# LayerNorm's small operations split anew between VectorE and GpSimd, warm-up products in ten groups, and a new order of work

## What was changed

For each LayerNorm, adding epsilon to the variance and changing the sign of the mean move from GpSimd to a new VectorE step `var`; GpSimd keeps the power and the product. Two waits of `stats` and `aggr` go, and one moves to `var`. The warm-up products come in ten groups of three (30 products, before 21), six groups ahead of the first `wsum` and four just ahead of the first `gate`. ScalarE's table warm-up writes a tile of its own. All four lists of steps are in a new order; here are their first rows, and the end of VectorE's.

```diff
-KEEP = (12, 9, 4)
+KEEP = (3,) * 10
-LN_STEPS = 2
+LN_STEPS = 3
...
     "tensor": parsed("""
-        keep.0 keep.1 wsum.0.0 wsum.0.1 T.0.0 T.0.1 wsum.1.0 wsum.1.1 gate.0 gate.1 gate.2 wsum.2.0 up.0.0
-        gate.3 gate.4 up.0.1 up.0.2 up.0.3 up.0.4 T.1.0 T.1.1 up.0.5 down.0.0 down.0.1 down.0.2 up.1.0 wnorm.0.0
+        keep.0 keep.1 keep.2 keep.3 keep.4 keep.5 wsum.0.0 wsum.0.1 T.0.0 T.0.1 wsum.1.0 wsum.1.1 keep.6 keep.7
+        keep.8 keep.9 gate.0 gate.1 gate.2 gate.3 wsum.2.0 up.0.0 up.0.1 gate.4 up.0.2 T.1.0 T.1.1 up.0.3 up.0.4
+        up.0.5 down.0.0 down.0.1 down.0.2 T.2.0 T.2.1 up.1.0 up.1.1 up.1.2 up.1.3 wnorm.0.0 down.0.3 down.0.4
...
     "vector": parsed("""
-        stats.F.0 aggr.F.0 thr.0 mark.0.0 quant.0.0 mark.0.1 quant.0.1 quant.0.2 quant.0.3 quant.0.4 thr.1
-        xlo.0.0 xlo.0.1 mark.1.0 stats.F.1 quant.0.5 quant.1.0 mark.1.1 aggr.F.1 quant.1.1 quant.1.2 hid.0.0
-        thr.2 quant.1.3 quant.1.4 mark.2.0 quant.2.0 hid.0.1 hid.0.2 mark.2.1 quant.1.5 stats.F.2 hid.0.3
-        hid.0.4 aggr.F.2 stats.F.3 hid.0.5 quant.2.1 hid.1.0 winorm hid.1.1 aggr.F.3 hid.1.2 setup res.0
+        stats.F.0 aggr.F.0 var.F.0 thr.0 mark.0.0 quant.0.0 mark.0.1 quant.0.1 quant.0.2 quant.0.3 quant.0.4
+        quant.0.5 thr.1 mark.1.0 xlo.0.0 xlo.0.1 quant.1.0 mark.1.1 stats.F.1 aggr.F.1 var.F.1 quant.1.1 thr.2
+        quant.1.2 quant.1.3 quant.1.4 quant.1.5 hid.0.0 hid.0.1 stats.F.2 aggr.F.2 var.F.2 hid.0.2 mark.2.0
+        quant.2.0 stats.F.3 hid.0.3 hid.0.4 hid.0.5 aggr.F.3 var.F.3 mark.2.1 hid.1.0 hid.1.1 quant.2.1 winorm
...
-        g.3 s.2 fin.0 y.2 m.3 fin.1 stats.F.4 aggr.F.4 gate.2 t1.3 t2.3 ms.2 y.3 gate.3 fin.2 stats.F.5 xlo.4.0
-        ms.3 aggr.F.5 xlo.4.1 fin.3 stats.F.6 aggr.F.6 hid.4.0 hid.4.1 hid.4.2 hid.4.3 xlo.5.0 xlo.5.1 hid.4.4
+        t1.1 xdt.3 ms.0 y.1 t2.2 gate.1 m.2 t1.2 fin.0 g.3 ms.1 s.2 y.2 gate.2 fin.1 stats.F.4 m.3 aggr.F.4
+        var.F.4 t1.3 t2.3 y.3 ms.2 gate.3 xlo.4.0 fin.2 stats.F.5 aggr.F.5 var.F.5 ms.3 xlo.4.1 fin.3 stats.F.6
+        aggr.F.6 var.F.6 hid.4.0 hid.4.1 hid.4.2 hid.4.3 xlo.5.0 xlo.5.1 hid.4.4 hid.4.5 hid.5.0 hid.5.1 hid.5.2
...
     "gpsimd": parsed("""
-        make.0 make.1 make.2 pow.F.0 make.3 make.4 make.5 bmask.0 pow.F.1 hlo.0.0 wimup hlo.0.1 hlo.0.2 xlo.1.0
-        xlo.1.1 hlo.0.3 hlo.0.4 pow.F.2 wiscale hlo.0.5 hlo.1.0 pow.F.3 hlo.1.1 hlo.1.2 xlo.2.0 xlo.2.1 pow.M.0
+        make.0 make.1 make.2 make.3 make.4 pow.F.0 pow.F.1 wimup hlo.0.0 hlo.0.1 pow.F.2 hlo.0.2 xlo.1.0 xlo.1.1
+        hlo.0.3 hlo.0.4 hlo.0.5 pow.F.3 hlo.1.0 hlo.1.1 wiscale xlo.2.0 xlo.2.1 hlo.1.2 hlo.1.3 pow.M.0 hlo.1.4
...
         def ln_stats(dve, kind, n):
             stats = ln_buf[kind][0]
             unit, tiles = ln_tiles(kind, n)
-            if 0 < n <= SPLIT:
-                dve.wait_ge(ln_step[kind], LN_STEPS * n)
...
         def ln_aggregate(dve, kind, n):
             stats, mv = ln_buf[kind][:2]
-            if 0 < n <= SPLIT:
-                dve.wait_ge(ln_pow[kind], 4 * n)
             dve.wait_ge(ln_step[kind], LN_STEPS * n + 1)
...
+        def ln_variance(dve, kind, n):
+            _, mv, veps, _, nmean, _ = ln_buf[kind]
+            cols = ln_cols(kind, n)
+            dve.wait_ge(ln_step[kind], LN_STEPS * n + 2)
+            if 0 < n <= SPLIT:
+                dve.wait_ge(ln_pow[kind], 2 * n)
+            nc.vector.tensor_scalar_mul(nmean[:, cols], mv[:, cols, 0], -1.0)
+            nc.vector.tensor_scalar_add(veps[:, cols], mv[:, cols, 1], LN_EPS).then_inc(ln_step[kind], 1)
+
         def ln_power(pool, kind, n):
 
-            _, mv, veps, rstd, shift = ln_buf[kind]
+            _, _, veps, rstd, nmean, shift = ln_buf[kind]
             cols = ln_cols(kind, n)
-            pool.wait_ge(ln_step[kind], LN_STEPS * n + 2)
+            pool.wait_ge(ln_step[kind], LN_STEPS * n + 3)
             if 0 < n <= SPLIT:
                 pool.wait_ge(xn_ready[kind], n)
-            nc.gpsimd.tensor_scalar(veps[:, cols], mv[:, cols, 1], LN_EPS, None, ALU.add).then_inc(ln_pow[kind], 1)
-            nc.gpsimd.tensor_scalar(shift[:, cols], mv[:, cols, 0], -1.0, None, ALU.mult).then_inc(ln_pow[kind], 1)
-            pool.wait_ge(ln_pow[kind], 4 * n + 2)
             nc.gpsimd.tensor_tensor(rstd[:, cols], veps[:, cols], mhalf[:, cols], ALU.pow).then_inc(ln_pow[kind], 1)
-            pool.wait_ge(ln_pow[kind], 4 * n + 3)
-            nc.gpsimd.tensor_tensor(shift[:, cols], shift[:, cols], rstd[:, cols], ALU.mult).then_inc(ln_pow[kind], 1)
+            pool.wait_ge(ln_pow[kind], 2 * n + 1)
+            nc.gpsimd.tensor_tensor(shift[:, cols], nmean[:, cols], rstd[:, cols], ALU.mult).then_inc(ln_pow[kind], 1)
...
             def act_warm(act):
                 act.wait_ge(ones_r, 1)
-                nc.scalar.activation(ms[0][:], ones[:, 0:1], ACT.Tanh)
+                nc.scalar.activation(warmed[:], ones[:, 0:1], ACT.Tanh)
```

More of the change, by code:

```diff
@@ L90 @@
     "tensor": parsed("""
-        keep.0 keep.1 wsum.0.0 wsum.0.1 T.0.0 T.0.1 wsum.1.0 wsum.1.1 gate.0 gate.1 gate.2 wsum.2.0 up.0.0
-        gate.3 gate.4 up.0.1 up.0.2 up.0.3 up.0.4 T.1.0 T.1.1 up.0.5 down.0.0 down.0.1 down.0.2 up.1.0 wnorm.0.0
-        up.1.1 down.0.3 up.1.2 down.0.4 down.0.5 up.1.3 T.2.0 T.2.1 up.1.4 down.1.0 down.1.1 down.1.2 up.1.5
-        up.2.0 T.3.0 down.1.3 up.2.1 t.0.0 down.1.4 t.0.1 down.1.5 T.3.1 up.2.2 dt.0.0 c.0.0 c.0.1 up.2.3 up.2.4
-        c.0.2 c.0.3 up.2.5 up.3.0 down.2.0 c.0.4 down.2.1 down.2.2 t.1.0 down.2.3 up.3.1 up.3.2 down.2.4 t.1.1
@@ new lines @@
+        keep.8 keep.9 gate.0 gate.1 gate.2 gate.3 wsum.2.0 up.0.0 up.0.1 gate.4 up.0.2 T.1.0 T.1.1 up.0.3 up.0.4
+        up.0.5 down.0.0 down.0.1 down.0.2 T.2.0 T.2.1 up.1.0 up.1.1 up.1.2 up.1.3 wnorm.0.0 down.0.3 down.0.4
+        down.0.5 up.1.4 up.1.5 T.3.0 down.1.0 down.1.1 down.1.2 up.2.0 up.2.1 t.0.0 t.0.1 down.1.3 T.3.1
+        down.1.4 down.1.5 dt.0.0 c.0.1 c.0.0 up.2.2 up.2.3 up.2.4 c.0.2 c.0.3 up.2.5 up.3.0 down.2.0 c.0.4
+        down.2.1 down.2.2 up.3.1 up.3.2 down.2.3 t.1.0 down.2.4 t.1.1 down.2.5 seg.0.0 up.3.3 dt.1.0 up.3.4
@@ new lines @@
+        X.0.0 X.0.1 up.3.5 X.0.2 down.3.0 X.0.3 c.1.0 c.1.1 down.3.1 down.3.2 down.3.3 down.3.4 down.3.5 B.0.0
+        c.1.2 c.1.3 c.1.4 t.2.0 t.2.1 ds.0.0 t.3.0 t.3.1 seg.1.0 dt.3.0 dt.2.0 ct.2.0 X.1.0 X.1.1 X.1.2 X.1.3
+        B.1.0 c.2.0 c.2.2 c.2.1 c.2.4 c.2.3 c.3.1 c.3.0 decays.0 decays.1 decays.2 decays.3 ds.1.0 decays.4
+        decays.5 c.3.2 c.3.3 c.3.4 decays.6 decays.7 c.3.5 decays.8 decays.9 B.2.0 decays.10 decays.11 seg.2.0
+        decays.12 decays.13 X.2.0 decays.14 X.2.1 decays.15 decays.16 z.3.0 X.2.2 X.2.3 z.3.1 xt.0 ds.2.0
@@ new lines @@
+        decays.17 decays.18 bg.0 decays.19 skipx.0 yst.0 xt.1 tds.0 yoff.0 z.3.2 xt.2 bg.1 diag.0 yoff.1 yst.1
+        tds.1 turn.0 bg.2 skipx.1 xt.3 diag.1 yst.2 yoff.2 out.0 bg.3 tds.2 turn.1 skipx.2 diag.2 out.1 z.3.3
+        yst.3 turn.2 yoff.3 skipx.3 diag.3 T.4.0 out.2 turn.3 T.4.1 out.3 up.4.0 up.4.1 tt.0 up.4.2 up.4.3 tt.1
+        down.4.0 up.4.4 down.4.1 up.4.5 down.4.2 up.5.0 down.4.3 up.5.1 up.5.2 down.4.4 up.5.3 up.5.4 down.4.5
+        up.5.5 down.5.0 down.5.1 down.5.2 down.5.3 down.5.4 down.5.5
@@ L106 @@
     """),
     "vector": parsed("""
-        stats.F.0 aggr.F.0 thr.0 mark.0.0 quant.0.0 mark.0.1 quant.0.1 quant.0.2 quant.0.3 quant.0.4 thr.1
-        xlo.0.0 xlo.0.1 mark.1.0 stats.F.1 quant.0.5 quant.1.0 mark.1.1 aggr.F.1 quant.1.1 quant.1.2 hid.0.0
-        thr.2 quant.1.3 quant.1.4 mark.2.0 quant.2.0 hid.0.1 hid.0.2 mark.2.1 quant.1.5 stats.F.2 hid.0.3
-        hid.0.4 aggr.F.2 stats.F.3 hid.0.5 quant.2.1 hid.1.0 winorm hid.1.1 aggr.F.3 hid.1.2 setup res.0
-        stats.M.0 aggr.M.0 hid.1.3 hid.1.4 hid.1.5 wilo.0 wilo.1 hid.2.0 res.1 stats.M.1 aggr.M.1 hid.2.1
@@ L128 @@
-        ms.3 aggr.F.5 xlo.4.1 fin.3 stats.F.6 aggr.F.6 hid.4.0 hid.4.1 hid.4.2 hid.4.3 xlo.5.0 xlo.5.1 hid.4.4
-        hid.4.5 hid.5.0 hid.5.1 hid.5.2 hid.5.3 hid.5.4 res.4 hid.5.5 res.5
+        stats.F.0 aggr.F.0 var.F.0 thr.0 mark.0.0 quant.0.0 mark.0.1 quant.0.1 quant.0.2 quant.0.3 quant.0.4
+        quant.0.5 thr.1 mark.1.0 xlo.0.0 xlo.0.1 quant.1.0 mark.1.1 stats.F.1 aggr.F.1 var.F.1 quant.1.1 thr.2
+        quant.1.2 quant.1.3 quant.1.4 quant.1.5 hid.0.0 hid.0.1 stats.F.2 aggr.F.2 var.F.2 hid.0.2 mark.2.0
@@ new lines @@
+        quant.2.0 stats.F.3 hid.0.3 hid.0.4 hid.0.5 aggr.F.3 var.F.3 mark.2.1 hid.1.0 hid.1.1 quant.2.1 winorm
+        hid.1.2 hid.1.3 res.0 stats.M.0 aggr.M.0 hid.1.4 var.M.0 setup hid.1.5 wilo.0 wilo.1 hid.2.0 hid.2.1
+        res.1 stats.M.1 aggr.M.1 conv.0.0.1 conv.0.1.1 var.M.1 hid.2.2 conv.0.1.2 conv.0.1.3 conv.0.0.2
+        conv.0.0.3 hid.2.3 hid.2.4 conv.0.2.1 conv.0.2.2 conv.0.2.3 dts.0.8 conv.0.3.1 conv.0.3.2 hid.2.5
+        hid.3.0 dts.0.9 dts.0.10 dts.0.11 dts.0.12 dts.0.13 conv.0.4.1 conv.0.3.3 conv.0.4.2 conv.0.4.3 dts.0.15
@@ new lines @@
+        dts.0.16 hid.3.1 hid.3.2 res.2 stats.M.2 w.0 aggr.M.2 hid.3.3 xwl.0.0 xwl.0.1 hid.3.4 xwl.0.2 hid.3.5
```

(33 more changed lines are left out.)

23 lines of the change are left out of this document (12 added, 11 removed).

## What the kernel has to compute

```python
def _layernorm(x, axis=-1, eps=1e-05):
    m = jnp.mean(x, axis=axis, keepdims=True)
    v = jnp.var(x, axis=axis, keepdims=True)
    return (x - m) / jnp.sqrt(v + eps)
...
        def _quantize(w):
            gamma = jnp.mean(jnp.abs(w))
            return jnp.clip(jnp.round(w / (gamma + EPS)), -1.0, 1.0)
...
        x1 = _bitlinear(x, w1)
        x2 = _bitlinear(x, w2)
        hidden = jax.nn.sigmoid(x1) * x2
        return _bitlinear(hidden, w3)
    x = L0_attn_hidden_states        # (2, 2048, 256)
    x = x + 0.5 * _L0_ffn_ref(_layernorm(x, axis=-1), L0_ffn_w1, L0_ffn_w2, L0_ffn_w3)
    x = x + _L0_attn_ref(_layernorm(x, axis=-1), ...)     # the mixer: projection, conv, scan, gated norm
    x = x + 0.5 * _L0_ffn_ref(_layernorm(x, axis=-1), L0_ffn_w1, L0_ffn_w2, L0_ffn_w3)
    return x
```

## Baseline

| what | value |
|---|---|
| time, median of 3 runs | 227.81 us (227.51 to 228.01) |
| profiled execution, its time | 227.5 us |
| its span, slowest core (core 0) | 225.9 us (the others 221.7 to 225.3) |
| PE busy | 201.7 us, 89% |
| ACT busy | 174.8 us, 77% |
| DVE busy | 163.0 us, 72% |
| POOL busy | 142.5 us, 63% |
| mean granted TensorE clock, core 0 | 0.985 |

### One profiled run, no edit

How to read it: one execution, slowest core, us unless ns; L and a number is a source line. 1 busy time by engine, 2 the same in 40 slices (tenths; PEclk the granted TensorE clock), 3 DMA queues, 4 the chain that set the end, 5 groups by cost and what they waited for, 6 DMA issues and landing times.

```text
span 225.9 us, 6100 instructions; the slowest of 8 cores (221.7 to 225.9 us)
## 1 busy us (share of the span) xinstructions
PE 201.7 (89%) x1889; PEld 128.1 (57%) x1889; DVE 163.0 (72%) x335; ACT 174.8 (77%) x379; POOL 142.5 (63%) x204
## 2 busy tenths in 40 slices
...
GB/s 119 260 306 322 151 5 3 0 0 3 1 4 0 0 1 3 0 6 0 0 3 0 1 1 3 0 0 3 3 3 4 3 3 3 3 0 4 1 3 93
DMA packets 9487, 7.46 MB, mean 33 GB/s; under 512 B 4784, under 2 KB 8560, under 8 KB 9456
## 3 DMA queue, kind: packets, MB, share of 16 engines
...
...
## 4 chain that ended last, share of the span: by engine, by line
PE 61%; ACT 12%; issue 10%; DVE 7%; POOL 6%; DMA 2%; ACTq 0%; DVEq 0%; POOLq 0%
PE bank L572 14%; PE bank L607 9%; PE bank L772 5%; PE bank L1213 4%; PE bank L1250 3%; PE bank L530 3%; PE bank L749 3%; DMA x<-x_in 2%; PE bank L763 2%; PE bank L1190 2%; PE bank L546 2%; PE bank L1180 2%; PE bank L1227 2%; DVE xc L1044 2%; PE bank L818 2%
## 5 line engine op out<-in xcount | busy, mean ns | idle before, releaser
L1044 DVE SCALAR_TENSOR_TENSOR xc_light<-bank,cw,xc_light 128x509 f32<-128x509 f32 x45 | 32.3, 741 | 2.3 <-ACT xc_light L860 1.2
L723 POOL TENSOR_TENSOR shared<-shared 128x512 f16<-128x512 f32 (+1 forms) x24 | 28.7, 1211 | 7.1 <-ACT shared L717 7.1
L772 PE MATMUL bank<-xnT,wi 128*128 128x512 f16 x126 | 29.7, 379 | 1.1 <-ACT lB L877 0.5
L572 PE MATMUL bank<-shared,w12T 128*128 128x512 f16 x132 | 30.6, 379 | 0.0
L607 PE MATMUL bank<-w3T,shared 128*128 128x256 f16 (+1 forms) x192 | 25.1, 283 | 0.0
L607 PEld LDWEIGHTS bank<-w3T,shared 128*128 128x128 f16 (+1 forms) x192 | 19.1, 101 | 5.8 <-issue 1.0
L1268 ACT ACTIVATE XB<-xdt 32x128 f32<-32x128 f32 x64 | 19.6, 307 | 1.9 <-PE bank L1213 1.2
L572 PEld LDWEIGHTS bank<-shared,w12T 128*128 128x128 f16 x132 | 12.8, 98 | 13.6 <-issue 0.2
L772 PEld LDWEIGHTS bank<-xnT,wi 128*128 128x128 f16 x126 | 11.6, 97 | 15.4 <-issue 4.0
L708 DVE SCALAR_TENSOR_TENSOR shared<-shared,bank 128x512 f32<-128x512 f32 (+1 forms) x19 | 12.6, 681 | 9.4 <-POOL shared L723 5.8
L717 ACT ACTIVATE shared<-shared 128x512 f16<-128x512 f32 (+1 forms) x24 | 14.3, 627 | 2.2 <-DVE shared L708 2.2
...
## 6 DMA issues: line engine op xcount, KB each, us to landing
...
```

Source lines behind the costliest of these rows:

```text
L572: ins = nc.tensor.matmul(dst[0:n, :], w12T[:, k, col:col + n], xsplit[f][j][:, k, 0:pass_tokens(f)], start=(k == 0 and j == 0), stop=(k == ...
L723: nc.gpsimd.tensor_tensor(low, src, high, ALU.subtract).then_inc(hlo_ready, 1)
L772: ins = nc.tensor.matmul(dst[:], wi16[jw][:, k, col:col + P], xnT[:, jx, k, :], start=(i == 0), stop=(i == len(PRODUCTS) - 1))
L1044: ins = nc.vector.scalar_tensor_tensor(out=dst[:, EDGE:], in0=src[:, EDGE - shift:UNIT - shift], scalar=cw[:, n, tap:tap + 1], in1=dst[:, ...
```

## Expected

VectorE and TensorE in turn were taken to bound weight preparation and the first feed-forward pass, then TensorE nearly throughout. Gains 1.0 - 0.4 + 1.0 + 0.6 = 2.2 us, discounted to 1.7, gave 226.1 us, range 223.6 to 228.7.

## Timing with the edit

Slower: a run takes 1.1% more time than it did.

The changed kernel is slower: its ratio to the kernel before is 1.0108, 95% interval 1.0066 to 1.0150, about 2.5 us.

The account below looks back on a forecast made before the run.

Parts of the forecast that it names:

- The new order elsewhere: Order of steps outside the places counted separately: counted as zero, with an uncertainty of over 2 us.
- The strongest way to the other side: Mixer stage: middle order and moved mask work stall it 3.5 us more than front gives; 229.0 us; chance of slower 0.23.
- Gate products at full rate: Twelve gate products from 17.25 us, 4.89 us before: full rate saves 2.3 us on TensorE, counted as 1.0.
- The early quantization: Second matrix's last quantization (1.23 us) now precedes the first hidden product, so TensorE need not stop: 0.6 us gained.
- Each LayerNorm chain 0.4 us shorter: Before each power, two GpSimd operations become two on VectorE: each chain shortens by about 0.4 us.
- 1.0 us together, less 0.4 for VectorE: First, last and perhaps one middle normalization gain 1.0 us; about 1.5 us more VectorE load costs 0.4 back.
- The discount: Sum of 2.2 us cut to 1.7, since VectorE, busiest beside TensorE later on, may take up front gains.

## Afterwards

### Why the prediction was wrong

The prediction was 226.1 us, 0.7% faster; the change made the kernel 1.08% slower, 2.5 us.

**The main cause.** The new order of VectorE's list puts eight copies ahead of the tap (a step of the convolution) that frees a PSUM bank, and beside the operations with which GpSimd makes a mask. With the copies moved four taps later, and nothing else changed, the ratio to the kernel before fell from 1.0108 to 0.9982, so this one placement costs 2.9 us, more than the whole loss. It acts in two ways. TensorE, which takes its steps in order, stood 4.04 us at the product that writes that bank. That such a wait costs time is shown by itself: delaying that one tap in the kernel before made a wait of 5.62 us and a kernel 3.0% slower. And the copies took 4.41 us, where they took 1.60 in the kernel before and 2.59 behind the tap: three of the eight took 0.97 to 1.21 us, beside the mask operations, and the others 0.18 or 0.19.

Which of the two weighs more is read from the traces, not from a run. Between the fourth unit's residual and the mixer's first tile VectorE was busy for 52.8 of 56.9 us, and for 49.9 of 53.0 us with the copies moved. Of these 3.9 us the shorter copies are 1.8, an operation that no longer starts together with one of GpSimd (0.47 instead of 1.39 us) is 0.9, and less idle time of VectorE, the only part by which TensorE's wait can have reached it directly, is 1.0. No run moved the mask operations alone.

**"The new order elsewhere counts as zero, with an uncertainty of over 2 us": this step failed.** The effect was of that size, but its sign was left to chance. The dependency could have been read from the listing: which step of another engine returns each bank, and what now stands in front of it. Averages hid it, since VectorE is full in that stretch before and after.

**The strongest way to the other side, a stall in the mixer stage by the new middle order and GpSimd's mask work, "and the time ends at 229.0": this came true in kind.** The executions on which the ratio rests took 230.03 and 230.75 us, and both of its parts were seen, the stall of 4.04 us and the copies held up beside the mask work. Its sum was not clear: 3.5 us more than the front gives is 231.3 us, and only 3.5 less the 2.2 of the gains is about 229.

**Gate products at full rate, 2.3 us on TensorE and 1.0 us in the time: right.** With the warm-up products alone twelve gate products took 2.75 us instead of 4.89, and the kernel was 1.2 us faster (0.9948, 0.9911 to 0.9984).

**The early quantization, 0.6 us: size open.** In the whole change the granted clock from 32 to 34 us is 1.00 instead of 0.50, and with the warm-up products alone a stretch at 0.50 remains between 30 and 34 us, so something else in the change ended it. The first unit's residual starts 1.6 us earlier in the kernel with the copies moved (44.8 against 46.4 us), of which the warm-up products alone give 1.4; but two kernels with the same order and warm-up up to there differ by 0.7 us at this mark, so 0.2 us says nothing, and the quantization was not tried by itself.

**Each LayerNorm chain 0.4 us shorter: right for the first; "1.0 us together, less 0.4 for VectorE": wrong in sign as a term by itself.** The first chain went from 2.66 to 2.26 us, but in three later ones of the changed kernel the last product, 0.20 us before, took 0.67, 0.95 and 1.11 us. With these operations moved alone the kernel was 2.0 us slower (1.0086, 1.0055 to 1.0118). Of that, 1.2 us came from a place without any LayerNorm: a product on GpSimd began 0.04 us ahead of a long one on VectorE instead of 0.23 us behind, and VectorE's took 3.18 us instead of 2.29. A memset of 0.20 us ahead of the GpSimd product turned this back and gave 0.57%. In the new order the same move is worth the opposite: taking it back there, with the copies already moved, cost 3.6%, most of it in a stretch where a product on four columns ran into VectorE's long operations and took 3.53 us instead of 0.20. The terms of the sum don't add; each holds for one order only.

The Trainium skill, page "SBUF — State Buffer", section "SBUF: two separate sides", says that GpSimd and VectorE, where VectorE's operation has two inputs in SBUF and GpSimd's reads SBUF, take a shared pair of ports as an exclusive lock, held for the whole instruction, and that the later one blocks fully. The durations agree: 2.29 and 2.99 us with VectorE first, 3.18 and 1.07 us with GpSimd first. The four-column product doesn't fit by its recorded start: it is ahead of VectorE's long operations (52.97 against 53.31 us), and it is the one that was held up.

**The discount, "front gains may be taken up by VectorE": too small.** With the copies moved, 2.7 us are gained up to the fourth unit's residual (101.4 against 104.1 us), and the rest of the kernel takes 119.0 us instead of 116.5. Which steps of the new order use these 2.5 us wasn't isolated by a run. The trace shows 1.9 us of longer operations of VectorE in that part: the copies still take 2.59 us instead of 1.60, and an operation ahead of them 1.38 instead of 0.49, each beside one of GpSimd. VectorE is busy for 9.35 to 9.9 us of each 10 from 120 to 150 us before, so it is the likely place, which is an argument and not shown.

**The price of the half clock behind the stall stays open.** The state products, which write that bank, took 6.15 us instead of 3.67, and from their start to the first tile of the mixer are 22.9 us with the stall and 22.8 without. The equal lengths don't show that the slow products were free. With the stall TensorE was busy for all of 22.94 us; without it, it was busy for 21.3 us, and VectorE for 22.7. An estimate from these rows: at the full rate TensorE would have needed 20.5 us, and VectorE's 21.9 us of work would have been the limit, about 1 us less.
